# Attention on one core: the last of the four row scatters of each unit is issued one step later, between the weighted exponentials and the weighted values on GpSimd

## The chip, the cores and the metric

The kernel runs on one core of one Trainium2 chip. The metric is the device time of one execution in microseconds. The time before is the median of three runs.

## The reference

One transformer layer on 4 x 1024 rows of 256 numbers: layer norm, windowed attention (16 heads of 16, a window of 7 neighbouring rows), layer norm and residual, then a mixture of 8 experts of which each row takes 2, layer norm and residual. Cut to what matters:

```
scores = einsum('bhld,bhlwd->bhlw', Q, Kw) / sqrt(DH)
attn = softmax(scores, axis=-1)
fw = attn * conn                     # conn: a softmax over the window, per head
fw = fw / (fw.sum(axis=-1) + 1e-09)
out = einsum('bhlw,bhlwd->bhld', fw, Vw) @ wo.T + bo
x = x + layernorm(out)
...
raw_gate = softmax(layernorm(x) @ gate)
topk_scores, topk_idx = top_k(raw_gate, 2)
...                                  # relu(x @ W1[e] + b1) @ W2[e] + b2, weighed by the gate
```

## The kernel before, in words

The 4096 rows lie as 32 tiles of 128 rows (`NT` = 32). The attention works through 16 units of `C` = 2 tiles (`NU` = 16). Every engine has its own list of stages with a lag each, and `run_steps` (L44) writes them out: in step t an engine runs, in the order of its list, the stage of lag n on unit t - n. On GpSimd `reuse` is `NU`, so all steps are unrolled and every unit number is a constant. Engines are tied together by semaphores alone; an instruction that waits holds up all that stand behind it on its engine.

The stages of one step t that the change and the prediction touch, by engine:

- GpSimd, in this order: `weigh_exp` (L834, lag 6) multiplies the exponentials by the connectivity weights, `rstd3` (L810 to L821, lag 8, four small instructions for the second layer norm), `values` (L712, lag 6, two large multiplications of 128x1792 into `wval`), `rstd2` (L810 to L821, lag 7, the first layer norm), `scatter` (L850, lag 10). `values` of a unit waits for `fw`, the finished weights.
- VectorE: `multiply` and `reduce_heads` (L984, L996, lag 6) make the scores, `largest_score` and `lower` (L1002, L1008) subtract the largest, `residual`, `stats3`, `moments3` (lag 8) come next, then, in every second step, `pick(0)` (L1098, waits for the router's logits) or `place(0)` (L1137, waits for TensorE's count of pairs). Behind these stand `sums` (L1016, waits for `weigh_exp`), `denominator` (L1024), `invert` (L1031) and `attention_weights` (L1036, makes `fw`), with more small steps of `pick` or `place` in between. In the next step `multiply` follows.
- ScalarE: `expo` (L1330, lag 6) makes the exponentials, `shift_x` (L1343, lag 8) waits for `rstd2`, `norm3` (L1350, lag 9) for `rstd3`, `evac_logits` (L1374, lag 9), `w2_high` (L1360, lag 13, waits until the scatters of a group have landed).
- TensorE: `window_sum` (L1455, lag 7, one step later on its list, so the unit whose `values` have just been made) sums the window, in two halves with the transposes of `turn_x2` (L733) in between, then `logits` (L1486), `count_pairs` (L1496), `out_product` (L1469), and while there are rows left to project, `qkv_then` (L1428) and `turn_x`.

The scatter: a group is two units, that is `G` = 4 tiles. For each tile of a group, an indirect DMA writes its 128 rows to the list of the row's first expert and, a second one, to that of its second expert. An odd unit sends the four tiles of its group to their first experts, the next even unit sends the same four to their second experts. So each unit from 1 on issues four indirect DMAs from the GpSimd queue, and after the last step `send` issues the last four: 64 in all. `place(3)` (L1153) writes the slots of a group, after it has waited for the scatters of the group two before, which used the same buffer.

Behind the attention stands the experts' stage, a loop over 39 tiles of 256 rows. Its loads wait on SyncE for all 64 scatters (L400).

Of the kernel before, what the change touches and what calls it, by code (L numbers as in the profile page):

```python
# [36 lines left out]
def need(eng, sem, count):  # L37

    if isinstance(count, int) and count <= 0:
        return  # L40
    eng.wait_ge(sem, count)


def run_steps(eng, n, stages, unroll=2, reuse=2):  # L44

    first = min(lag for lag, _ in stages)
    stages = [(lag - first, stage) for lag, stage in stages]
    most = max(lag for lag, _ in stages)  # L50

    def step(t, at, edge):
        for lag, stage in stages:
            if not edge or 0 <= t - lag < n:
                stage(t - lag, (at - lag) % unroll)

    start = -(-(most + reuse) // unroll) * unroll
    turns = max(0, (n - start) // unroll)
    if turns < 2:
        start, turns = n + most, 0  # L60
    for t in range(start):
        step(t, t % unroll, True)
    if turns:
        with eng.Fori(0, turns) as i:
            for at in range(unroll):
                step(unroll * i + (start + at), at, False)
        for t in range(start + unroll * turns, n + most):
            step(t, t % unroll, True)


def build(nc, x, wqkvT, woT, bo, cw1, cb1, cw2, cb2, cw3, cb3, gate, w1, b1, w2, b2, consts, out):
# [8 lines left out]
    WH = WIN * H  # L80
    KC = D // P
    E, _, F = w1.shape
    FC = F // P
    TOPK = E // 4
# [11 lines left out]
    NU = NT // C  # L96
    GROUP = NT // 4
    G = 2 * C
# [7 lines left out]
    with ExitStack() as top:  # L106
# [30 lines left out]
        def apart(eng, *waits):  # L137


            waits = [(s, n if isinstance(n, int) else eng.to_reg(n)) for s, n in waits]  # L140
            eng.wait_ge(s_const, 16)
            for s, n in waits:
                need(eng, s, n)
# [563 lines left out]
        def weighted(eng, on, u, c, lo, hi):  # L707

            eng.wait_ge(s_fw, u + 1)
            need(eng, s_ws, C * u + c - 1)  # L710
            n = (hi - lo) * H
            return on.tensor_tensor(  # L712
                wval[:, c, lo * D:hi * D].rearrange("p (a d) -> p a d", d=DH),
                fw[:, c, lo * H:hi * H].rearrange("p (a o) -> p a o", o=1).to_broadcast([P, n, DH]),
                V[:, ds((u * C + c + lo) * D, (hi - lo) * D)].rearrange("p (a d) -> p a d", d=DH),
                ALU.mult)
# [65 lines left out]
        @block.gpsimd  # L782
        def _(pool):


            number = dict(allow_small_or_imprecise_dtypes=True)
            nc.gpsimd.iota(past[:, :], [[P, BLOCKS * TILES]], base=0, channel_multiplier=0,
                           **number).then_inc(s_iota, 1)
            nc.gpsimd.iota(Q[:, :, D], [[1, NT]], base=0, channel_multiplier=NT,
                           **number).then_inc(s_iota, 1)  # L790
            nc.gpsimd.iota(fill[:, D:D + 1], [[1, 1]], base=N, channel_multiplier=1,
                           **number).then_inc(s_iota, 1)

            pool.wait_ge(s_const, 16)
            for i, n in enumerate((3, 0, 1, 2)):
                r = slice(n * GROUP, (n + 1) * GROUP)
                pool.wait_ge(s_mom0, 7 * i + 7)
                nc.gpsimd.tensor_tensor(ln0[:, 1, r], ln1s[:, 4, r], halves.to_broadcast([P, GROUP]),
                                        ALU.pow).then_inc(s_rstd0, 1)
                pool.wait_ge(s_rstd0, i + 1)  # L800
                nc.gpsimd.tensor_tensor(ln0[:, 0, r], ln1s[:, 0, r], ln0[:, 1, r],
                                        ALU.mult).then_inc(s_nm0, 1)

            def rstd(m, u, used):

                var = lmv[m][:, :, 1]
                mean = lmv[m][:, :, 0]
                pair = lambda a: a.to_broadcast([P, C])
                pool.wait_ge(s_lmv[m], C * u + C)
                nc.gpsimd.tensor_tensor(lve[m][:, :], var, pair(epss), ALU.add).then_inc(s_lve[m], 1)  # L810
                need(pool, s_lnm[m], u)
                nc.gpsimd.tensor_tensor(lneg[m][:, :], mean, pair(minus),
                                        ALU.mult).then_inc(s_lneg[m], 1)
                pool.wait_ge(s_lve[m], u + 1)
                for sem_, n in used:
                    need(pool, sem_, n)
                nc.gpsimd.tensor_tensor(lrs[m][:, :], lve[m][:, :], pair(halves),
                                        ALU.pow).then_inc(s_lrs[m], 1)
                pool.wait_ge(s_lneg[m], u + 1)
                pool.wait_ge(s_lrs[m], u + 1)  # L820
                nc.gpsimd.tensor_tensor(lnm[m][:, :], lneg[m][:, :], lrs[m][:, :],  # L821
                                        ALU.mult).then_inc(s_lnm[m], 1)

            def rstd2(u, k):
                rstd(0, u, ((s_x1, C * u),))

            def rstd3(u, k):
                rstd(1, u, ((s_xn2, u),))

            def weigh_exp(u, k):  # L830
                pool.wait_ge(s_exp, u + 1)
                need(pool, s_zs, u)
                need(pool, s_fw, u)
                nc.gpsimd.tensor_tensor(ew[:, 1], ew[:, 0],  # L834
                                        conn[:, :].rearrange("p (o a) -> p o a", o=1)
                                        .to_broadcast([P, C, WH]), ALU.mult).then_inc(s_wt, 1)

            def values(u, k):
                pool.wait_ge(s_vs, u + 4)
                if isinstance(u, int) and u == 0:  # L840
                    pool.wait_ge(s_vhalo[0], 16 * HALVES * B)
                if not (isinstance(u, int) and u < NU // 4):
                    pool.wait_ge(s_vhalo[1], 16 * HALVES * B)
                for c in range(C):
                    weighted(pool, nc.gpsimd, u, c, 0, WIN).then_inc(s_wv, 1)

            def send(u, g, n):

                for i in range(G):
                    nc.gpsimd.indirect_dma_start(  # L850
                        rows_in, bass.IndirectOffsetOnAxis(ap=slots[:, g, n, i:i + 1], axis=0),
                        Q[:, ds((u - 1) * C + i, 1), :].rearrange("p o d -> p (o d)"),
                        None).then_inc(s_scat[g], 16)

            def scatter(u, k):
                if k % 2 == 1:
                    apart(pool, (s_slots, u + 1), (s_first, u + 1), (s_xn2, u + 1))
                    send(u, k // 2, 0)
                elif not (isinstance(u, int) and u == 0):
                    send(u - 1, (k // 2 + 1) % 2, 1)  # L860

            pool.wait_ge(s_cn, 15)
            run_steps(pool, NU, [(6, weigh_exp), (8, rstd3), (6, values), (7, rstd2),
                                 (10, scatter)], 4, NU)
            send(NU - 1, (NU // 2 + 1) % 2, 1)
            stage5_pool(pool)


# [697 lines left out]
```

## Time and profile before

| | us |
|---|---|
| median of 3 runs (lowest, highest) | 665.66 (665.2, 666.22) |
| the profiled execution: its own time | 665.96 |
| its span, first to last instruction | 664.1 |
| GpSimd busy (share of the span) | 343.0 (52%) |
| TensorE busy | 531.9 (80%) |
| VectorE busy | 469.1 (71%) |
| ScalarE busy | 331.7 (50%) |

The times of the rows below count from the start of the span. The attention with its 16 units takes about the first half of the span, the experts the second. A bracket behind a row is the time for which the engine sat idle before it, and the instruction that ended the idle time. PE is TensorE, PEld its weight loads, DVE is VectorE, ACT is ScalarE, POOL is GpSimd, SP is SyncE.

### The profile page before, as it was taken

To read this page: it belongs to the slowest core of one execution; us is meant where nothing else is said; L and a number is where in the kernel's file an instruction comes from. 1 tells how busy PE (TensorE), PEld (TensorE's weight loads), DVE (VectorE), ACT (ScalarE), POOL (GpSimd) and SP (SyncE) were. 2 spreads that over 40 slices of the span, in tenths; PEclk is the share of its full clock that TensorE was granted. 3 is DMA by queue.
4 is the path that set the end of the run, shared out by engine and by line. 5 is a ranking of instruction groups with operands and counts; after the bars stand their busy time and mean duration, and the time that the engine had idled before them with its cause. 6 is when DMAs were issued, how large, how long until landed. Compare 5 with 4: busy or idle time off the path is not lost.

```text
span 664.1 us, 13523 instructions
## 1 busy us (share of the span) xinstructions
PE 531.9 (80%) x3870; PEld 495.5 (75%) x3871; DVE 469.1 (71%) x1062; ACT 331.7 (50%) x637; POOL 343.0 (52%) x370
## 2 busy tenths in 40 slices
PE   7996999999989866767404999999999999998000
PEld 2775889999888756667303999999999999997000
DVE  6559787888888888883576676676666666664493
ACT  1462344444444322222322777676776767763393
POOL 2204556578878787878670124334343343434294
PEclk9797999999999978877655999999999999999555
DMA  9336101112122222122164223232222322311893
GB/s 318 48 66 167 33 32 34 33 56 65 65 64 65 64 64 65 63 65 66 57 192 110 55 76 97 65 95 83 76 95 63 95 80 79 95 48 65 299 347 129
DMA packets 38811, 62.00 MB, mean 93 GB/s; under 512 B 9397, under 2 KB 27728, under 8 KB 38256
## 3 DMA queue, kind: packets, MB, share of 16 engines
q1 hardware_dynamic: 30144, 41.21, 21.2%
q0 software_dynamic: 6816, 18.69, 7.7%
q10 hardware_dynamic: 1808, 1.58, 0.9%
q8 instruction: 21, 0.34, 0.2%
q14 instruction: 22, 0.18, 0.1%
HBM read 33.10 MB, written 26.83 MB: 90 GB/s over the span
## 4 chain that ended last, share of the span: by engine, by line
PE 53%; POOL 20%; issue 11%; DVE 5%; DMA 5%; ACT 4%; SPq 1%; POOLq 0%; DVEq 0%; ACTq 0%
POOL wval L712 8%; POOL rows_in L850 8%; PE psC L687 6%; PE psC L688 6%; PE psC L692 6%; PE psA L1428 5%; PE psC L1455 5%; PE psA L668 3%; PE psA L669 3%; PE psA L670 3%; PE psB L669 3%; PE psB L668 3%; PE psB L670 3%; PE psT L637 3%; PE psC L1428 2%
## 5 line engine op out<-in xcount | busy, mean ns | idle before, releaser
L595 POOL DMA_INDIRECT rows_back<-ysb,xid x78 | 93.5, 1199 | 172.3 <-DVE xid L543 159.2
L1455 PE MATMUL psC<-con,wval 128*128 128x128 f32 x896 | 114.4, 290 | 30.6 <-POOL wval L712 30.6
L1455 PEld LDWEIGHTS psC<-con,wval 128*128 128x128 f32 x896 | 111.2, 205 | 33.5 <-issue 33.4
L712 POOL TENSOR_TENSOR wval<-fw,V 128x1792 f32<-128x1792 f32 x32 | 103.2, 3245 | 25.5 <-DVE fw L1036 24.1
L687 PE MATMUL psC<-w2l,hTh 128*128 x312 | 84.0, 302 | 0.0
L688 PE MATMUL psC<-w2h,hTh 128*128 x312 | 77.4, 282 | 0.0
L850 POOL DMA_INDIRECT rows_in<-Q,slots x64 | 64.1, 1002 | 23.6 <-issue 23.3
L524 DVE TENSOR_TENSOR w1l<-w1r,w1h 128x1024 fp32r<-128x1024 f32 x39 | 47.8, 1225 | 31.2 <-issue 30.4
L984 DVE TENSOR_TENSOR prod<-psB,K 128x1792 f32<-128x1792 f32 x32 | 64.3, 2014 | 6.4 <-ACT psB L1323 5.3
L996 DVE TENSOR_REDUCE raw<-prod 128x112 f32<-128x1792 f32 x32 | 63.2, 1999 | 0.0
L687 PEld LDWEIGHTS psC<-w2l,hTh 128*128 128x128 f32 x312 | 59.6, 191 | 0.0
L688 PEld LDWEIGHTS psC<-w2h,hTh 128*128 128x128 f32 x312 | 59.1, 189 | 0.0
L692 PE MATMUL psC<-w2h,hTl 128*128 x312 | 49.8, 282 | 0.0
L1428 PE MATMUL psA<-wqkv,early 128*128 128x256 f32 x208 | 49.4, 393 | 0.0
L668 PE MATMUL psA<-xgh,w1l 128*128 128x256 f32 x160 | 47.6, 298 | 0.1
L455 ACT CAST w1h<-w1r 128x1024 fp32r x39 | 41.0, 1051 | 10.6 <-issue 10.2
L1343 ACT ACTIVATE xm<-xs,ln_shift 128x256 f32<-128x256 f32 x32 | 14.5, 502 | 63.4 <-POOL ln_shift L821 63.4
L552 DVE TENSOR_TENSOR hTl<-K,hTh 128x512 fp32r<-128x512 f32 x39 | 27.0, 692 | 27.0 <-ACT hTh L470 27.0
L669 PE MATMUL psA<-xgh,w1h 128*128 128x256 f32 x160 | 46.0, 288 | 0.0
L670 PE MATMUL psA<-xgl,w1h 128*128 128x256 f32 x160 | 45.9, 287 | 0.0
L1428 PEld LDWEIGHTS psA<-wqkv,early 128*128 128x128 f32 x208 | 41.0, 199 | 5.9
L668 PE MATMUL psB<-xgh,w1l 128*128 128x256 f32 x152 | 44.3, 292 | 0.0
(215 smaller groups left out, 1291.2 us busy)
## 6 DMA issues: line engine op xcount, KB each, us to landing
xg<-rows_in SPq DMA_DIRECT2D x39, 258.0 KB, 2.7
yp<-rows_back SPq DMA_DIRECT2D x16, 512.0 KB, 5.0
xs<-in_x SPq DMA_DIRECT2D x4, 1024.0 KB, 11.4
w1r<-in_w SPq DMA_DIRECT2D x8, 512.0 KB, 3.7
w2r<-in_w SPq DMA_DIRECT2D x8, 512.0 KB
out_x<-fin SPq DMA_DIRECT2D x8, 512.0 KB, 3.3
rows_in<-fill SPq DMA_DIRECT2D x11, 258.0 KB, 5.3
rows_back<-ysb,xid POOLq DMA_INDIRECT x78, 2.4
```

The lines of the kernel that those rows point to most:

```text
L595: nc.gpsimd.indirect_dma_start(rows_back, bass.IndirectOffsetOnAxis(ap=xid[:, k, b:b + 1], axis=0), ysb[:, k, b, :], None).then_inc(s_yst[ ...
L668: nc.tensor.matmul(bank, w1l[:, k, w], xgh[:, k, c, :], start=(c == 0), stop=False)
L669: nc.tensor.matmul(bank, w1h[:, k, w], xgh[:, k, c, :], start=False, stop=False)
L670: mm = nc.tensor.matmul(bank, w1h[:, k, w], xgl[:, k, c, :], start=False, stop=(c == KC - 1))
L687: nc.tensor.matmul(bank, hTh[:, k, f, rows], w2l[:, w], start=False, stop=False)
L688: nc.tensor.matmul(bank, hTh[:, k, f, rows], w2h[:, w], start=False, stop=False)
L692: mm = nc.tensor.matmul(bank, hTl[:, k, f, rows], w2h[:, ds(e * EW + f * D, D)], start=False, stop=(f == FC - 1))
L712: return on.tensor_tensor(wval[:, c, lo * D:hi * D].rearrange("p (a d) -> p a d", d=DH), fw[:, c, lo * H:hi * H].rearrange("p (a o) -> p a ...
L850: nc.gpsimd.indirect_dma_start(rows_in, bass.IndirectOffsetOnAxis(ap=slots[:, g, n, i:i + 1], axis=0), Q[:, ds((u - 1) * C + i, 1), :].rea ...
L984: nc.vector.tensor_tensor(prod[:, c, :].rearrange("p (w d) -> p w d", w=WIN), psQd[:, c * D:(c + 1) * D].rearrange("p (o d) -> p o d", o=1 ...
L1428: mm = nc.tensor.matmul(bank[:, c * D:(c + 1) * D], lhsT[:, c, i, :], wqkv[:, i, n * D:(n + 1) * D], start=(i == 0), stop=(i == KC - 1))
L1455: mm = nc.tensor.matmul(psW[:, (i * C + c) * P:(i * C + c + 1) * P], wval[:, c, w * D + i * P:w * D + (i + 1) * P], ident, start=(w == 0), ...
```

## The change

`send` takes the list of tiles to send, and `scatter` becomes a maker of two stages. One, with lag 10 and at its old place at the end of the step, sends tiles 0 to 2 of a group (the waits of an odd unit stand in front of it, as before). The other, with lag 11, sends tile 3; it stands in GpSimd's list between `rstd3` and `values`, so the fourth scatter of unit u is issued in the step after that of its other three. It has no waits of its own. The closing `send` still issues four. Nothing else changes.

```
-            def send(u, g, n):
-
-                for i in range(G):
+            def send(u, g, n, some):
+
+                for i in some:
                     nc.gpsimd.indirect_dma_start(
...
-            def scatter(u, k):
-                if k % 2 == 1:
-                    apart(pool, (s_slots, u + 1), (s_first, u + 1), (s_xn2, u + 1))
-                    send(u, k // 2, 0)
-                elif not (isinstance(u, int) and u == 0):
-                    send(u - 1, (k // 2 + 1) % 2, 1)
+            def scatter(some):
+                def stage(u, k):
+                    if k % 2 == 1:
+                        if 0 in some:
+                            apart(pool, (s_slots, u + 1), (s_first, u + 1), (s_xn2, u + 1))
+                        send(u, k // 2, 0, some)
+                    elif not (isinstance(u, int) and u == 0):
+                        send(u - 1, (k // 2 + 1) % 2, 1, some)
+                return stage
 
             pool.wait_ge(s_cn, 15)
-            run_steps(pool, NU, [(6, weigh_exp), (8, rstd3), (6, values), (7, rstd2),
-                                 (10, scatter)], 4, NU)
-            send(NU - 1, (NU // 2 + 1) % 2, 1)
+            run_steps(pool, NU, [(6, weigh_exp), (8, rstd3), (11, scatter(range(G - 1, G))),
+                                 (6, values), (7, rstd2), (10, scatter(range(G - 1)))], 4, NU)
+            send(NU - 1, (NU // 2 + 1) % 2, 1, range(G))
```

## Rows read from the trace of the kernel before

**Rows 1.** The page: the chain that ended last, by engine and by line

```profile
PE 53%; POOL 20%; issue 11%; DVE 5%; DMA 5%; ACT 4%; SPq 1%; POOLq 0%; DVEq 0%; ACTq 0%
POOL wval L712 8%; POOL rows_in L850 8%; PE psC L687 6%; PE psC L688 6%; PE psC L692 6%; PE psA L1428 5%; PE psC L1455 5%; PE psA L668 3%; PE psA L669 3%; PE psA L670 3%; PE psB L669 3%; PE psB L668 3%; PE psB L670 3%; PE psT L637 3%; PE psC L1428 2%
```

**Rows 2.** Who waited for whom: us in total, times, longest us

```profile
POOL wval L712 <- DVE fw L1036: 24.1, 14, 4.2
```

**Rows 3.** GpSimd in order of time (start, us, instruction, idle before)

```profile
152.64 6.45 POOL L712 TENSOR_TENSOR wval<-fw,V 128x1792 f32<-128x1792 f32 x2 [1.58 <-DVE fw L1036]
...
160.88 1.06 POOL L850 DMA_INDIRECT rows_in<-Q,slots  x1 [0.49 <-issue]
...
168.81 6.45 POOL L712 TENSOR_TENSOR wval<-fw,V 128x1792 f32<-128x1792 f32 x2 [1.01 <-DVE fw L1036]
...
181.09 0.96 POOL L850 DMA_INDIRECT rows_in<-Q,slots  x1 [0.30 <-issue]
182.06 0.68 POOL L834 TENSOR_TENSOR ew<-ew,early 128x224 f32<-128x224 f32 x1
...
186.07 6.45 POOL L712 TENSOR_TENSOR wval<-fw,V 128x1792 f32<-128x1792 f32 x2 [2.03 <-DVE fw L1036]
...
302.11 6.44 POOL L712 TENSOR_TENSOR wval<-fw,V 128x1792 f32<-128x1792 f32 x2 [1.01 <-DVE fw L1036]
```

**Rows 4.** VectorE in order of time: the sums, and what stands before two of them

```profile
149.78 0.92 DVE L1016 TENSOR_REDUCE zs<-ew 128x64 f32<-128x448 f32 x1 [0.98 <-POOL ew L834]
...
199.88 0.91 DVE L1016 TENSOR_REDUCE zs<-ew 128x64 f32<-128x448 f32 x1 [1.32 <-POOL ew L834]
...
249.69 0.91 DVE L1016 TENSOR_REDUCE zs<-ew 128x64 f32<-128x448 f32 x1 [0.78 <-POOL ew L834]
...
266.55 0.92 DVE L1016 TENSOR_REDUCE zs<-ew 128x64 f32<-128x448 f32 x1 [0.90 <-POOL ew L834]
...
282.05 0.19 DVE L1098 TENSOR_REDUCE gmax<-lgt  x1 [1.62 <-ACT lgt L1374]
282.87 0.92 DVE L1016 TENSOR_REDUCE zs<-ew 128x64 f32<-128x448 f32 x1 [0.64 <-POOL ew L834]
...
299.10 0.19 DVE L1137 TENSOR_TENSOR gpos<-psT,base 128x32 f32<-128x32 f32 x1 [0.79 <-PE psT L1498]
299.75 0.91 DVE L1016 TENSOR_REDUCE zs<-ew 128x64 f32<-128x448 f32 x1 [0.47 <-POOL ew L834]
```

**Rows 5.** TensorE in order of time: two projections, one window sum

```profile
150.46 3.62 PE L1428 MATMUL psA<-wqkv,early 128*128 128x256 f32 x16
...
165.96 3.62 PE L1428 MATMUL psA<-wqkv,early 128*128 128x256 f32 x16
...
239.08 4.80 PE L1455 MATMUL psC<-con,wval 128*128 128x128 f32 x28 [6.00 <-POOL wval L712]
```

**Rows 6.** GpSimd in order of time, behind the last values

```profile
319.14 0.67 POOL L810 TENSOR_TENSOR ln_var<-ln_moments,con 128x2 f32<-128x2 f32 x1 [2.43 <-DVE ln_moments L1051]
...
326.38 0.21 POOL L810 TENSOR_TENSOR ln_var<-ln_moments,con 128x2 f32<-128x2 f32 x1
...
339.02 0.96 POOL L850 DMA_INDIRECT rows_in<-Q,slots  x1 [0.74 <-issue]
...
346.62 1.21 POOL L850 DMA_INDIRECT rows_in<-Q,slots  x1 [0.30 <-issue]
348.14 1.97 POOL L850 DMA_INDIRECT rows_in<-Q,slots  x1 [0.30 <-issue]
```

**Rows 7.** VectorE in order of time, behind the last values

```profile
325.31 0.25 DVE L1051 BATCH_NORM_AGGREGATE ln_moments<-ln_stats 128x2 f32<-128x6 f32 x2
...
345.77 8.04 DVE L721 TENSOR_TENSOR w2l<-w2r,w2h 128x1024 fp32r<-128x1024 f32 x7
```

**Rows 8.** GpSimd in order of time: one scatter beside the row of Rows 9

```profile
195.66 0.96 POOL L850 DMA_INDIRECT rows_in<-Q,slots  x1 [0.31 <-issue]
```

**Rows 9.** VectorE in order of time: an operation with two inputs in SBUF

```profile
195.85 0.39 DVE L1008 TENSOR_TENSOR low_s<-raw,top_s 128x224 f32<-128x224 f32 x1
```

## The prediction

> **What bounds the kernel now.** I read the page's chain first. Over the whole span TensorE holds more than half of it, but GpSimd holds 20%, and two of its lines alone, `values` L712 and the scatter L850, 8% each [rows 1]. Taken in order of time, that chain runs on GpSimd through most of the second half of the attention: values, small steps, four scatters, `weigh_exp`, values again. The next view is who waited for whom: GpSimd idles before L712 for `fw`, 24.1 us in 14 waits [rows 2]. So GpSimd's order of work sets the length of a step, and within it there is one hole, in front of the values. GpSimd's own order of time shows both sides of it. `weigh_exp` follows the fourth scatter without a gap (181.09 + 0.96 against 182.06), and the hole alternates: 1.01 us in the step that ends at 168.81, 2.03 in the one that ends at 186.07 [rows 3]. The step is long when VectorE has `pick` stages between the sums and `fw`, short when it has `place` stages.
>
> From 152.64 to 302.11 ten starts of values follow each other, units 6 to 15 [rows 3]. In each of these ten steps the change takes one scatter away from in front of `weigh_exp` and puts one into the hole.
>
> **The cost, part by part.** (a) Removed from between the values and `weigh_exp`: a scatter that follows another one, 0.30 + 0.96 = 1.26 us (the scatter at 181.09) [rows 3]. This shortens the way to `weigh_exp`, hence to `fw`.
>
> (b) Added in the hole: a scatter that follows a small operation. Such a one is the first of each unit; without waits in front it takes 0.49 + 1.06 = 1.55 us (at 160.88) [rows 3]. The trace has no scatter at the new place. Bounds: 1.26 us as above from below, and 0.49 + 1.97 = 2.46 from above, with the longest scatter there is [rows 6]. I take 1.55, as its neighbour is of the same kind, `ln_shift`. In a long step it fits: 1.55 against a hole of 1.58 to 2.03, so all of (a) is won, 1.26. In a short step it overruns the hole by 1.55 - 1.01 = 0.54, a little more with hand-over, 0.56: 1.26 - 0.56 = 0.70 is won.
>
> (c) What can be late next. `weigh_exp` earlier by 1.26 is worth nothing unless VectorE is ready for the sums. Its idle time before the sums is the room [rows 4]. At 149.78 it is 0.98. For the five steps after that the smallest is 1.32, so 1.26 fits, barely. In the last four it is 0.78, 0.90, 0.64 and 0.47, because something else has just been waited for: the logits through ScalarE at 282.05, the pair count at 299.10 [rows 4]. These go through TensorE, which by then has no projection left, stands idle for 6.00 us and then needs 4.80 us for the first half of a window sum [rows 5]. That is a loop of its own, from values through window sum, logits, `pick(0)`, sums and `fw` back to values, and the scatter is not in it.
>
> So each step wins the smaller of its room and of (a) less (b):
> - unit 6: 0.98 (room)
> - units 7 to 11: 0.70, 1.26, 0.70, 1.26, 0.70
> - unit 12: 0.78 (room); unit 13: 0.70; unit 14: 0.64 (room); unit 15: 0.47 (room)
>
> The sum is 8.2 us at the start of the last values. TensorE's own pace allows it: with a projection a step takes it 165.96 - 150.46 = 15.5 us [rows 5], where a pair of steps, 33.43 from 152.64 to 186.07 [rows 3], shrinks to 31.5, 15.7 each.
>
> (d) Behind the last values. The next wait is `rstd2` of the last unit at 319.14, for VectorE's moments, which come from the last values through TensorE [rows 6]; it moves by 8.2. In front of it nothing of the scatter shows, in either order. From there on GpSimd has the same 20 scatters as before. One moves from before the last `rstd3` (326.38) to behind it. That `rstd3` found its moments ready at 325.56 [rows 6, 7], so it and all VectorE does after it gain 0.8, but the scatters, which run nearly without a hole (0.74 at 339.02) up to the last at 348.14, gain nothing: the added one takes up the 0.8 and the hole. The experts' loads wait for the 64th scatter. Something is lost instead: the last two scatters take 1.21 and 1.97 instead of 0.96, beside VectorE's L721 which begins at 345.77 [rows 6, 7]. If L721 starts 0.8 earlier against them, one more scatter is stretched. Bounds 0 and 1.0 (one scatter at 1.97 for 0.96); I take 0.5.
>
> (e) At nothing: the program text and its waits. The wait in front of an odd unit stays with tile 0, in the step before, so tile 3 never waits. A later scatter could hold `place(3)`, which reuses its buffer four steps later, and ScalarE's `w2_high`, a step later. Both have a step, some 15 us, of cover; without it each would cost what the scatter is late, 1.5 us, every second step. SyncE's queue waits for scatters only at the end. GpSimd's queue gets as many DMAs, in the same order.
>
> Sum: 8.2 - 0.5 = 7.7. The profiled execution took 665.96 around its span of 664.1, so 658.3; the median of the runs lies 0.30 lower: 658.0.
>
> **A rule against the change.** A scatter ran from 195.66 to 196.62, and VectorE's L1008, with both inputs in SBUF, began and ended inside it in 0.39 us [rows 8, 9]: it wasn't held up. The Trainium skill, SBUF — State Buffer, section Who interferes with whom, says that a VectorE operation with two SBUF inputs and a GpSimd one that reads SBUF take turns on a shared port, the later one waiting out the whole of the earlier. Rows 8 and 9 speak against this for a scatter.
>
> **The rivals.**
> 1. *The scatter holds up `fw`.* `fw` L1036 reads two SBUF tiles, as the `pick` stages before it do. Were they held behind the scatter, `fw` would come later by at most the scatter's length, 1.06 us, in the five long steps (in short steps the values wait for the scatter in any case): 8.2 - 5.3 - 0.5 = 2.4, so 663.3 at worst. Rows 8 and 9 are against it. This is what the skill's rule would do here. Chance 0.04.
> 2. *VectorE and TensorE become the bound everywhere*, as in the last four steps, or the scatter costs more than 1.55. With the room of those four (mean 0.70, and 0.5 in short steps) in all ten: 6.0 - 0.5, so 660.2. With 2.46 for each scatter a short step loses 0.19 and a long one wins 0.83: 3.2 - 0.5, so 663.0. For it: the margins at 199.88 (1.32 against 1.26) and of TensorE (15.5 against 15.7) are thin. Against: the scatters inside the attention all take about 1 us. Chance 0.17.
> 3. *It is all won.* The new scatter fits the short hole as well, and the last four steps find VectorE ready since TensorE idles less and starts faster: 10 x 1.26 = 12.6, less 0.5, so about 653.6. Against: 0.30 + 0.96 already overruns 1.01. Chance 0.09.
> 4. *Slower.* The place is the hole; the mechanism, a scatter that waits there until VectorE has finished the product L984, which starts right behind `fw`. With a price P for the scatter, a short step gains 1.26 - (P - 1.01), a long one 1.26 - (P - 2.03): the pair comes out even at P = 2.78. One product, about 2 us, on top of 1.55 makes 3.55, so a short step loses 1.28, a long one 0.26, all ten 7.7: 673.4. The longest scatter, 0.49 + 1.97, stays below the turning point. Chance 0.04.
> 5. *It does nothing.* If GpSimd were not the bound, and `fw` came when it comes whatever `weigh_exp` does, the time stays at 665.7. Against: the sums start on `weigh_exp` in each step [rows 4]. Chance 0.04.
>
> **How the numbers follow.** The forecast has the remaining 0.62; by the bounds of (b) and (d) its own range is 656.3 to 659.8. The range to 8 in 10 takes in most of rival 2 above and part of rival 3 below: 654.5 to 661.5. What it leaves out is rivals 1, 4 and 5, the dear end of 2 and the far end of 3, some 0.20. Faster by over 0.2% (1.3 us, about what a measurement of this kernel can tell from no change): 0.62 + 0.04 + 0.17 + 0.09 = 0.92; same 0.04; slower 0.04.
>
> **What the changed profile would show.** A scatter between `ln_shift` and each L712 from unit 6 on, about 1.06 us long and 0.49 behind it; three behind `rstd2`. The wait of L712 for `fw` falls from 24.1 us to below 10, with none in short steps. The starts of units 6 and 15 lie 149.5 us apart less 7.2, so near 142.3. VectorE's idle time before the sums shrinks to nearly nothing, and from unit 12 on `pick(0)` and `place(0)` are followed at once by the sums. The last scatter starts some 8 us earlier. I'd be wrong if the new scatter took over 2 us, if L1036 or L984 got longer beside it, or if the gain were gone again between the last values and the first load of the experts.

## The result, and the profile after

| | median us (lowest to highest, runs) |
|---|---|
| before | 665.43 (664.65 to 666.22, 4) |
| changed | 659.31 (658.84 to 660.08, 4) |

The ratio is 0.9909, with an interval of 0.9892 to 0.9926: 6.1 us less. The profiled execution took 659.11 around a span of 657.2.

The page of the changed kernel: the chain that ended last.

```profile
PE 62%; POOL 17%; issue 9%; DVE 5%; DMA 3%; ACT 2%; SPq 0%; DVEq 0%; POOLq 0%; ACTq 0%
PE psC L1458 11%; POOL wval L712 6%; PE psC L687 6%; PE psC L692 6%; PE psC L688 6%; PE psA L1431 5%; POOL rows_in L850 5%; PE psA L668 3%; PE psA L669 3%; PE psA L670 3%; PE psB L669 3%; PE psB L670 3%; PE psB L668 3%; PE psT L637 3%; PE psC L1431 2%
```

Against [rows 1], GpSimd's two lines fell from 8% each to 6% and 5%, and the window sum (L1455 before, L1458 now, as three lines were added) rose from 5% to 11%. A different engine holds part of the attention now. GpSimd in order of time shows where.

```profile
149.42 1.06 POOL L850 DMA_INDIRECT rows_in<-Q,slots  x1 [0.48 <-issue]
151.06 6.45 POOL L712 TENSOR_TENSOR wval<-fw,V 128x1792 f32<-128x1792 f32 x2 [0.58 <-DVE fw L1039]
...
165.40 1.06 POOL L850 DMA_INDIRECT rows_in<-Q,slots  x1 [0.49 <-issue]
166.49 6.46 POOL L712 TENSOR_TENSOR wval<-fw,V 128x1792 f32<-128x1792 f32 x2
...
182.53 6.44 POOL L712 TENSOR_TENSOR wval<-fw,V 128x1792 f32<-128x1792 f32 x2 [0.49 <-DVE fw L1039]
...
246.54 6.43 POOL L712 TENSOR_TENSOR wval<-fw,V 128x1792 f32<-128x1792 f32 x2 [1.55 <-DVE fw L1039]
...
280.03 6.43 POOL L712 TENSOR_TENSOR wval<-fw,V 128x1792 f32<-128x1792 f32 x2 [1.93 <-DVE fw L1039]
...
296.36 6.43 POOL L712 TENSOR_TENSOR wval<-fw,V 128x1792 f32<-128x1792 f32 x2 [0.92 <-DVE fw L1039]
```

The moved scatter takes 1.06 us, 0.49 behind `ln_shift`. In a short step (166.49) the values follow it without any idle time; in a long one (182.53) 0.49 us of the hole is left, as in [rows 3] 2.03 - 1.55. But from 246.54 on holes are back, nearly as wide as before: `fw` is late for another reason. The steps, from one start of values to the next, with what the prediction gave each:

| values of unit | before | changed | won | forecast |
|---|---|---|---|---|
| 6 | 17.11 | 16.39 | 0.72 | 0.98 |
| 7 | 16.17 | 15.43 | 0.74 | 0.70 |
| 8 | 17.26 | 16.04 | 1.22 | 1.26 |
| 9 | 16.18 | 15.44 | 0.74 | 0.70 |
| 10 | 17.27 | 16.04 | 1.23 | 1.26 |
| 11 | 16.17 | 15.45 | 0.72 | 0.70 |
| 12 | 17.06 | 17.08 | -0.02 | 0.78 |
| 13 | 16.17 | 16.03 | 0.14 | 0.70 |
| 14 | 17.01 | 17.46 | -0.45 | 0.64 |
| 15 | 16.18 | 16.33 | -0.15 | 0.47 |

Six steps win 5.37 where 5.60 was forecast; the last four lose 0.48 where a gain of 2.59 was. What came last in them, on VectorE in order of time:

```profile
243.34 0.19 DVE L1101 TENSOR_REDUCE gmax<-lgt  x1 [2.41 <-ACT lgt L1377]
243.45 0.94 DVE L1019 TENSOR_REDUCE zs<-ew 128x64 f32<-128x448 f32 x1
...
260.08 0.19 DVE L1140 TENSOR_TENSOR gpos<-psT,base 128x32 f32<-128x32 f32 x1 [1.12 <-PE psT L1501]
260.19 0.91 DVE L1019 TENSOR_REDUCE zs<-ew 128x64 f32<-128x448 f32 x1
```

In the kernel before, the same two waits:

```profile
248.72 0.19 DVE L1098 TENSOR_REDUCE gmax<-lgt  x1 [1.07 <-ACT lgt L1374]
...
265.45 0.19 DVE L1137 TENSOR_TENSOR gpos<-psT,base 128x32 f32<-128x32 f32 x1 [0.29 <-PE psT L1498]
```

The sums have no idle time of their own left, where [rows 4] had 0.78 and 0.90 us of it: VectorE now waits 2.41 us instead of 1.07 for the logits, 1.12 instead of 0.29 for the pair count. Both come through TensorE, whose first half of the window sum got longer:

```profile
232.86 5.64 PE L1458 MATMUL psC<-con,wval 128*128 128x128 f32 x28 [5.36 <-POOL wval L712]
...
265.95 6.14 PE L1458 MATMUL psC<-con,wval 128*128 128x128 f32 x28 [3.66 <-POOL wval L712]
...
299.74 6.31 PE L1458 MATMUL psC<-con,wval 128*128 128x128 f32 x28 [3.66 <-POOL wval L712]
```

For the first of these, [rows 5] had 4.80 behind an idle time of 6.00: here TensorE was idle for less long, and the sum still took longer. The granted clock shows where the time went; this is the view by stretches, the idle one and the window sum behind it (after the busy times of PE, PEld, DVE, ACT and POOL come the clock as a share of 2.4 GHz, the DMA share and GB/s). The changed kernel:

```profile
227.50:232.86 5.36, 0.00 (x2) 0.03 (x1) 4.87 (x13) 1.09 (x2) 4.76 (x5) 0.81 0.07 25
232.86:238.50 5.64, 5.64 (x30) 5.64 (x31) 5.57 (x7) 0.91 (x2) 4.86 (x6) 0.58 0.19 47
```

The kernel before, the same two stretches:

```profile
233.07:239.08 6.01, 0.01 (x2) 0.03 (x1) 5.19 (x13) 1.09 (x2) 4.85 (x7) 0.68 0.06 22
239.08:243.90 4.82, 4.82 (x30) 4.82 (x31) 4.82 (x5) 0.44 (x2) 4.20 (x5) 0.69 0.09 10
```

In both, TensorE stood idle and the clock fell to the lower of its two levels, 1.2 GHz, on the way. In the kernel before more of the slow time lay in the idle stretch (0.68 granted there, 0.69 in the sum); in the changed kernel more of it lay in the sum (0.81 and 0.58). The Trainium skill, TensorE: Matmul & The Clock Gate, section Part 1: The HAM clock gate, says that the clock is halved when TensorE hasn't been busy of late; the rows agree, with 0.58 granted in the sum behind 5.36 us of idleness.

The shorter idle time isn't shown to be the reason. How early in it the clock falls differs from one execution to another: in the last of the experiments below, whose attention is that of the kernel before, the same sum took 6.25 us behind 6.01 of idleness.

Behind the last values, GpSimd in order of time: `rstd2` and `rstd3` of the last unit, and the last two scatters.

```profile
314.01 0.66 POOL L810 TENSOR_TENSOR ln_var<-ln_moments,con 128x2 f32<-128x2 f32 x1 [2.76 <-DVE ln_moments L1054]
...
320.44 0.19 POOL L810 TENSOR_TENSOR ln_var<-ln_moments,con 128x2 f32<-128x2 f32 x1 [0.35 <-DVE ln_moments L1054]
...
342.10 1.97 POOL L850 DMA_INDIRECT rows_in<-Q,slots  x1 [0.30 <-issue]
344.37 1.96 POOL L850 DMA_INDIRECT rows_in<-Q,slots  x1 [0.30 <-issue]
```

Against [rows 6], `rstd2` starts 5.13 us earlier, `rstd3` 5.94 and the last scatter only 3.77. Yet the experts' first transposes start 6.09 earlier. The chain in order of time shows the last scatter and its way to memory. The changed kernel:

```profile
344.37 3.54 DMA rows_in<-Q,slots
```

The kernel before:

```profile
348.14 5.73 DMA rows_in<-Q,slots
```

It landed 3.54 us after its start instead of 5.73.

### The profile page after: what moved, and what is told of

It reads as the page before. It is cut to its first block, busy times and chain, and to the rows that moved or that the text cites. A ratio compares the mean times of both kernels' runs of the same rounds, so it can differ in the third digit from the quotient of the medians.

```text
span 657.2 us, 13523 instructions
## 1 busy us (share of the span) xinstructions
PE 533.4 (81%) x3870; PEld 498.2 (76%) x3871; DVE 469.1 (71%) x1062; ACT 330.8 (50%) x637; POOL 345.8 (53%) x370
## 4 chain that ended last, share of the span: by engine, by line
PE 62%; POOL 17%; issue 9%; DVE 5%; DMA 3%; ACT 2%; SPq 0%; DVEq 0%; POOLq 0%; ACTq 0%
PE psC L1458 11%; POOL wval L712 6%; PE psC L687 6%; PE psC L692 6%; PE psC L688 6%; PE psA L1431 5%; POOL rows_in L850 5%; PE psA L668 3%; PE psA L669 3%; PE psA L670 3%; PE psB L669 3%; PE psB L670 3%; PE psB L668 3%; PE psT L637 3%; PE psC L1431 2%
## 5 line engine op out<-in xcount | busy, mean ns | idle before, releaser
L1458 PE MATMUL psC<-con,wval 128*128 128x128 f32 x896 | 118.3, 296 | 23.0 <-POOL wval L712 23.0
L1458 PEld LDWEIGHTS psC<-con,wval 128*128 128x128 f32 x896 | 115.2, 212 | 25.2 <-issue 25.2
L712 POOL TENSOR_TENSOR wval<-fw,V 128x1792 f32<-128x1792 f32 x32 | 103.1, 3244 | 17.8 <-DVE fw L1039 16.3
L850 POOL DMA_INDIRECT rows_in<-Q,slots x64 | 66.8, 1043 | 25.0 <-issue 24.7
L987 DVE TENSOR_TENSOR prod<-psB,K 128x1792 f32<-128x1792 f32 x32 | 64.3, 2016 | 6.1 <-ACT psB L1326 5.1
```

The lines of the kernel that those rows point to most:

```text
L712: return on.tensor_tensor(wval[:, c, lo * D:hi * D].rearrange("p (a d) -> p a d", d=DH), fw[:, c, lo * H:hi * H].rearrange("p (a o) -> p a ...
L850: nc.gpsimd.indirect_dma_start(rows_in, bass.IndirectOffsetOnAxis(ap=slots[:, g, n, i:i + 1], axis=0), Q[:, ds((u - 1) * C + i, 1), :].rea ...
L987: nc.vector.tensor_tensor(prod[:, c, :].rearrange("p (w d) -> p w d", w=WIN), psQd[:, c * D:(c + 1) * D].rearrange("p (o d) -> p o d", o=1 ...
L1458: mm = nc.tensor.matmul(psW[:, (i * C + c) * P:(i * C + c + 1) * P], wval[:, c, w * D + i * P:w * D + (i + 1) * P], ident, start=(w == 0), ...
```

## The experiments

Each run was timed beside the kernel before on its chip; the medians of before were 664.8 to 665.0.

**Moved for units 1 to 6 only.** The steps of values 6 to 11 get the change, the others not.

```
+                    tiles = some if u <= 6 else (range(G) if 0 in some else ())
...
+                        send(u, k // 2, 0, tiles)
```

> The fourth scatter is moved for units 1 to 6 only (the steps of values 6 to 11); from unit 7 on all four stay at the end of the step. Theory A (the last four steps are set by the way values, window sum, logits or pair count, sums, fw, on which the scatter does not lie): these six steps carry the whole gain, their starts shrink by 5.4 us as in the changed kernel, the last four stay at 16.2 and 17.0 us, and the time is 5 to 6.5 us under the kernel before. Rival B (every moved scatter brings its share, and the last four steps lose it to something else): 6 of 10 shares, about 3.7 us under the kernel before.

Measured: 660.07, ratio 0.9925 (0.9907 to 0.9944), 5.0 us less. The six steps are 5.2 us shorter than before in sum (16.37, 15.65, 16.03, 15.44, 16.04, 15.43), the last four take 66.59 us against 66.42. This is A in the trace; the time alone lies at A's lower edge, and its interval doesn't exclude B.

**Moved from unit 7 on only.**

```
+                    tiles = some if u > 6 else (range(G) if 0 in some else ())
...
+                        send(u, k // 2, 0, tiles)
```

> The fourth scatter is moved only from unit 7 on (the steps of values 12 to 15 and the steps behind them). Theory A: next to nothing, 0 to 1 us under the kernel before, the last four steps no shorter than 0.5 us in sum. Rival B: about 2.4 us under the kernel before.

Measured: 664.54, ratio 0.9986 (0.9975 to 0.9997). The last four steps take 66.13 us against 66.42. So in these steps the moved scatter wins 0.3 us in all in this trace. The time is 0.2 to 1.7 us under the kernel before by its interval, so B with its 2.4 is out. The two halves add up: 0.9925 x 0.9986 = 0.9911, against 0.9909 for the whole.

**The changed kernel with TensorE kept busy.** Ones into a bank that is free by then, in place of the idle time.

```
+            def keep_busy(u, k):
+                if 10 <= u <= 14:
+                    pe.wait_ge(s_qs, NU + 3)
+                    for _ in range(18):
+                        nc.tensor.matmul(psQ[:, :], onesb[:, :], ...)
...
-                               (1, qkv_then), (2, connect)], 2, NU)
+                               (1, qkv_then), (2, connect), (7, keep_busy)], 2, NU)
```

> The changed kernel, with 18 matmuls of ones into an unused bank (nothing reads them) at the end of each of TensorE's steps from the window sum of unit 10 to that of unit 14, where it otherwise stands idle for 4 to 5 us. Theory A: the first half of the window sum, 5.6 to 6.3 us at a granted clock of 0.53 to 0.58, falls to about 3.4 at full clock; the last four steps fall to 15.5 and 16.0 us (3.9 us in sum), and the wait behind the last values by up to 2.7 more: 651 to 655 us. Rival B (GpSimd and VectorE hold these steps whatever TensorE does): 659, as the changed kernel.

Measured: 652.88, ratio 0.9818 (0.9800 to 0.9836), 12 us under the kernel before. TensorE in order of time:

```profile
226.70 4.05 PE L1523 MATMUL psA<-onesb 128*128 128x512 bf16 x18
232.24 3.36 PE L1458 MATMUL psC<-con,wval 128*128 128x128 f32 x28 [1.49 <-POOL wval L712]
```

The same, by stretches:

```profile
232.24:235.60 3.36, 3.36 (x30) 3.36 (x31) 3.36 (x5) 0.00 (x0) 3.36 (x4) 1.00 0.00 0
```

The clock stays at its upper level, the first half of the window sum falls from 5.64 to 3.36 us, and the last four steps take 15.82, 15.44, 15.80 and 15.45: 62.51 in sum, 4.39 less than in the changed kernel. The wait of `rstd2` behind the last values' start falls from 17.65 to 14.94. On VectorE the logits are there before the sums again, which wait for GpSimd:

```profile
240.44 0.18 DVE L1101 TENSOR_REDUCE gmax<-lgt  x1
241.57 0.92 DVE L1019 TENSOR_REDUCE zs<-ew 128x64 f32<-128x448 f32 x1 [0.95 <-POOL ew L834]
```

Against the kernel before, these four steps win 66.42 - 62.51 = 3.91 us, what (a) less (b) gives where nothing else comes last (2 x 1.26 + 2 x 0.70 = 3.92). So TensorE at its lower clock was what kept the change from its effect in them; B is out. This kernel is the fastest of all those run.

**The kernel before with TensorE kept busy.** The same lines in the kernel before.

> The kernel before with the same 18 matmuls in the same steps. Theory A: there the window sum is not the last to arrive, as the sums wait for GpSimd with 0.5 to 0.9 us to spare, so the ten steps stay as they are; only the wait behind the last values gets shorter, by up to 2.5 us: 663 to 665.4. Rival C (a faster TensorE helps by itself, independent of the scatter): as much gained as the changed kernel gains by it, 4 to 6.5 us, so 659 to 661.

Measured: 662.48, ratio 0.9963 (0.9949 to 0.9977), 2.6 us less by the medians. The last four steps take 66.39 us, as before (66.42); `rstd2` comes 14.71 us behind the last values' start instead of 17.03, and this 2.3 is nearly all of it. The ones kept the clock up only in part here: two of the five first halves took 4.81 and 4.99 us, with 0.68 and 0.66 granted, behind idle times of 3.20 and 3.15; the other three took 3.36. VectorE's idle time before the four sums is 1.79, 0.90, 2.26 and 0.74 us, where [rows 4] has 0.78, 0.90, 0.64 and 0.47. C is out. A faster TensorE alone is worth 2.6, the scatter alone 6.1, both together 12: in the last four steps each needs the other.

**A fifth scatter in the hole, none taken away.** The added half of the change alone, in the kernel before. The counts of the scatters' semaphores go from 4 to 5 for each unit.

```
+                nc.gpsimd.indirect_dma_start(
+                    rows_more, bass.IndirectOffsetOnAxis(ap=slots[:, g, n, i:i + 1], axis=0), ...)
...
-            run_steps(pool, NU, [(6, weigh_exp), (8, rstd3), (6, values), (7, rstd2),
+            run_steps(pool, NU, [(6, weigh_exp), (8, rstd3), (11, extra), (6, values), (7, rstd2),
```

> The kernel before with its four scatters at the old place, and a fifth one of the same 128 rows in the hole in front of the values, into a tensor that nothing reads: the added half of the change without the removed half. Theory (the moved scatter costs 1.55 us, and the hole hides 1.0 us of it in a short step, all of it in a long one): short steps 16.17 + 0.56 = 16.7 us, long steps unchanged at 17.0 to 17.3, L1036 and L984 no longer than before. Rival (the scatter holds up the weights or the products on VectorE): long steps longer by 0.5 to 1 us. Behind the last slots one or two more scatters stand in GpSimd's queue: if the last scatter sets the start of the experts, this comes 1.3 to 2.5 us later after the slots than the 19.4 us of before; if the fills of the list tails set it, it stays at 19.4.

Measured in the steps: five short ones of 16.66 to 16.71 us, 0.51 longer than before; five long ones of 17.06 to 17.30, longer by 0.05 on average. GpSimd in order of time, a short and a long one:

```profile
167.99 1.06 POOL L864 DMA_INDIRECT rows_more<-Q,slots  x1 [0.40 <-issue]
169.08 6.46 POOL L713 TENSOR_TENSOR wval<-fw,V 128x1792 f32<-128x1792 f32 x2
...
184.82 1.06 POOL L864 DMA_INDIRECT rows_more<-Q,slots  x1 [0.48 <-issue]
186.38 6.44 POOL L713 TENSOR_TENSOR wval<-fw,V 128x1792 f32<-128x1792 f32 x2 [0.50 <-DVE fw L1051]
```

So of the 1.5 us that the scatter takes the hole hides 1.0 in a short step and all in a long one. `fw` takes 404 ns on average, against 390 without it, the product on VectorE 2016 against 2014: neither waits for the scatter. Only in short steps, where `fw` runs inside a scatter, it takes 0.43 to 0.44 us, and there the values wait for the scatter in any case. The time, 675.03 (ratio 1.0145), is longer for what comes behind the last values: there the first transposes of the experts come 25.5 us behind the last slots instead of 19.4. My 1.3 to 2.5 was too little, as 13 scatters are still to be issued there against 8, three of the five more being extra ones, and some are stretched to 1.97 us.

**Two scatters in the hole**, with TensorE kept busy.

```
-            run_steps(pool, NU, [(6, weigh_exp), (8, rstd3), (11, scatter(range(G - 1, G))),
-                                 (6, values), (7, rstd2), (10, scatter(range(G - 1)))], 4, NU)
+            run_steps(pool, NU, [(6, weigh_exp), (8, rstd3), (11, scatter(range(G - 2, G))),
+                                 (6, values), (7, rstd2), (10, scatter(range(G - 2)))], 4, NU)
```

> The changed kernel with busy TensorE, and two scatters of four in the hole instead of one. Theory (with one moved, GpSimd is without a hole in short steps, so where a scatter stands no longer matters there; in long steps 0.3 to 0.5 us of hole are left): short steps stay at 15.45 us, long ones fall from 15.8 or 16.05 to no less than 15.5; 0.5 to 2 us under the kernel with one moved. Rival (each scatter in the hole is worth some 0.7 us whatever stands there): short steps 14.7, some 7 us less.

Measured: 658.78, ratio 0.9907 (0.9888 to 0.9926), 5.9 us more than with one moved. The theory missed, and so did its rival. Three long steps do fall, to 15.55 and 15.73, but that of unit 14 rises to 16.38 and the short ones to 16.24 and more; in the two traces the ten steps lose 4.2 us, and the stretch from the last values to the experts 2.3. GpSimd in order of time:

```profile
226.49 0.19 POOL L810 TENSOR_TENSOR ln_var<-ln_moments,con 128x2 f32<-128x2 f32 x1 [0.72 <-DVE ln_moments L1054]
...
228.33 1.12 POOL L850 DMA_INDIRECT rows_in<-Q,slots  x1 [0.49 <-issue]
229.76 0.96 POOL L850 DMA_INDIRECT rows_in<-Q,slots  x1 [0.30 <-issue]
230.73 6.46 POOL L712 TENSOR_TENSOR wval<-fw,V 128x1792 f32<-128x1792 f32 x2
```

GpSimd comes so early that `rstd3`, which stands in front of the scatters, must wait for VectorE, and both scatters then lie between VectorE's moments and the values. Work in a hole is free only while the engine with the hole sets the step.

**Busy to the end, and busy to the last logits.** Ones also in front of the last logits (10 matmuls for unit 14, 3 for unit 15) and of unit 15's transposes (12), and 4 at the end of the step of its window sum; in the first of the two runs also in front of the last counts, and 76 ahead of the experts.

```
+                if u == 14: ones(10)
...
+            ones(76)
```

> The changed kernel with busy TensorE, and more such matmuls of ones behind the last values: in front of the last transposes, logits and counts, and for some 16 us ahead of the experts' stage. Theory (what runs at half the clock there is on the path): transposes and logits of the last units at full clock give 1 to 2 us, the first matmuls of the experts 1 to 2 us more: 2 to 4 us under the kernel with busy TensorE alone. Rival (the fills and loads set this stretch): no change. If the clock falls while the ones run, they take up to 33 us and the kernel gets slower by up to 13.

> The changed kernel with busy TensorE, and ones in front of the last two units' transposes and logits as well, none in front of the last counts nor ahead of the experts. Theory: the last transposes and logits, 1.1 and 1.9 us at half the clock, fall by up to 1.3 us, so 0.5 to 1.5 us under the kernel with busy TensorE alone. Rival: the waits around them take it up, no change.

Measured: 653.43 (ratio 0.9820, 0.9800 to 0.9839) and 654.40 (ratio 0.9842, 0.9828 to 0.9855), neither faster than 652.88. In the second the last slots come 31.7 us behind the last values' start instead of 32.9, as expected, but the experts 53.4 instead of 52.2: VectorE's L721, now earlier too, stands beside one more of the last scatters, three of which take 1.97 us. The rival holds there, GpSimd's queue being last. In the first, the ones themselves ran at the low level for a time and were late; by stretches:

```profile
319.40:325.30 5.90, 5.90 (x16) 2.04 (x17) 2.36 (x13) 1.13 (x2) 4.38 (x6) 0.50 0.27 98
325.50:342.00 16.50, 16.50 (x80) 7.24 (x76) 14.06 (x37) 2.60 (x5) 10.40 (x10) 1.00 0.78 210
342.00:345.84 3.84, 0.00 (x1) 0.03 (x1) 1.52 (x2) 1.05 (x1) 0.00 (x0) 0.99 0.42 82
345.84:350.00 4.16, 3.67 (x15) 2.90 (x16) 2.42 (x3) 2.12 (x3) 0.00 (x0) 0.50 0.59 178
```

**Fills behind the scatters**, in the kernel before: SyncE and ScalarE wait for all 64 scatters before they fill the tails of the lists.

```
+            for n in range(2):
+                sp.wait_ge(s_scat[n], 16 * TOPK * NT // 2)
             end_lists(sp, s_tail[0], 0, E // 2)
```

> The kernel before, with the eight fills of the list tails issued only after all 64 scatters have landed. Theory (in the kernel before the last scatter starts 9.9 us after the last slots, but lands 5.7 us after its start as the fills occupy the DMA engines at that time): without the fills beside it, it lands 2.5 to 3.6 us after its start; the experts start later, by the fills that now stand in a row behind the scatters, some 5 to 12 us. Rival (the landing of the last scatter is late for another reason, as VectorE's work beside it): it lands 5 to 6 us after its start here too.

One execution: 673.34. The chain in order of time:

```profile
348.53 2.50 DMA rows_in<-Q,slots
```

The last scatter lands 2.50 us after its start, not 5.73. This alone doesn't tell what held it up in the kernel before: ScalarE's wait put off VectorE's L721 too, to 358.11, so the scatter now stands beside neither, and it takes 0.96 us on GpSimd instead of 1.97. The other traces part the two. In nine of them (all but the one with a fifth scatter) the last scatter stands beside L721 and takes 1.96 or 1.97 us. It lands 4.93 to 5.73 us after its start where the last fill was issued 4.0 to 4.1 us before it (the kernel before, also with busy TensorE; the change for units 1 to 6 only; busy to the end), and 3.48 to 3.55 us where 6.3 to 8.6 lie between (the changed kernel and four others). So L721 goes with 1.0 us, on GpSimd, and the fills with the 1.4 to 2.2 us by which the landing takes longer than 3.5.

This run shows one thing more. Up to the fills it is the kernel before, and the steps of values 6 to 11 take 100.26 us, as there (100.16). But its last four take 68.08 instead of 66.42, VectorE's sums find no idle time in them, and the first halves of the window sums take 5.96 to 6.31 us. TensorE in order of time, the first of them:

```profile
238.99 6.25 PE L1457 MATMUL psC<-con,wval 128*128 128x128 f32 x28 [6.01 <-POOL wval L712]
```

And the same one in the run that moves the scatter from unit 7 on, before any is moved there:

```profile
240.49 5.25 PE L1459 MATMUL psC<-con,wval 128*128 128x128 f32 x28 [6.01 <-POOL wval L712]
```

With [rows 5] that is 4.80, 5.25 and 6.25 us for the same work behind the same idle time. The idle stretch had 0.68, 0.76 and 0.94 of the clock, the sum 0.69, 0.62 and 0.52.

## Why the prediction came out as it did

**What bounds the kernel** was right for the first six steps: GpSimd, with a hole in front of the values. The fifth scatter and the steps' table show (a) and (b) in their sizes: 1.55 forecast, 0.49 + 1.06 measured, 0.70 and 1.26 won forecast, 0.72 to 0.74 and 1.22 to 1.23 measured (units 7 to 11). Rivals 1 and 4 are out: the scatter took 1.06 us, and `fw` inside one 0.43 to 0.46 us in the changed kernel against 0.39, only in short steps, where it costs nothing. Unit 6 won 0.72 instead of 0.98, as VectorE still idled for 0.24 us before its sums.

**Step (c), the room of the last four steps, failed.** It read the room off one execution of the kernel before, as if TensorE's part of the loop had a fixed length. It named the loop and the 4.80 us, but not that this length hangs on the clock after TensorE's own idle time. The sum took 5.64 to 6.14 us in the steps to unit 15, and 2.59 forecast became -0.48. The busy TensorE shows the cause: with the clock up, the same four steps win 3.91 against the kernel before, more than forecast, since the room was no longer short. That the shorter step made the sum slower isn't shown: the run with the fills last takes 5.96 to 6.31 us for it without any moved scatter. Against its four steps, 68.08, the 66.90 of the changed kernel would be a gain. What makes the clock fall earlier in one execution than in another stays open. Rival 2 had the right mechanism for these steps; rival 3 hoped that a TensorE that idles less would start faster, and it started slower.

**Step (d), behind the last values, had the wrong sign.** `rstd2` moved by 5.13 us: the steps won 4.89, the last window sum, 6.31 us instead of 5.68, took 0.62 back, and 0.86 is where this execution was ahead before the first moved scatter. `rstd3` did gain the 0.8 and the last scatter did lose, 1.36 us instead of the 0.5 (and over the bound of 1.0). But the loss cost nothing: in the kernel before the last scatter, once issued, landed late beside the fills. I had followed it to its issue and not to its landing. So 0.96 us were won from `rstd2` to the experts, 0.34 from the last values on, where 0.5 was to be lost.

**Sum.** From the start of values 5 to the first transposes of the experts the profiled kernels differ by 4.89 - 0.62 + 0.96 = 5.23 us, forecast 7.7. The two executions as a whole differ by 6.85, as 0.86 lie ahead of the first moved scatter and some 0.8 behind the experts' start, where the change touches nothing; the medians differ by 6.1. So the range held, but that the forecast of 658.0 came within 1.3 us of 659.31 is in part luck: (c) was too high by 3.1, and (d) and differences that the change doesn't make gave some of it back. The upper end of the forecast's own range, 659.8, doesn't follow from its bounds: with 2.46 for each scatter, the room of each step, and 1.0 lost in (d), some 1.5 us are left of the gain, so about 664.

Of the signs, a scatter of 1.06 us stands in front of each values, without a wait behind it in the first short steps. But GpSimd's wait for `fw` fell from 24.1 to 16.3 us and not below 10, and the starts of units 6 and 15 lie 145.3 us apart and not 142.3: both are step (c) again.

## What to carry to other kernels

A hole in front of a wait hides work only while the engine that has the hole sets the step; move one piece, and look again who is last before moving the next. Room read off one execution can be that execution's own: behind the same idle time TensorE's part took 4.80 us in one and 6.25 in another, and a few matmuls that nobody reads, which kept its clock up, were worth as much again as the change. Follow a DMA to its landing and not to its issue, and see what else is in flight then.

## What was not expected of the hardware

The same 28 matmuls behind the same 6.0 us of idleness took 4.80, 5.25 and 6.25 us in three executions with the same code up to there, as the low level of the clock lay differently over the two stretches. Gaps of 1.4 to 2.0 us between full steps left the clock at 1.00; behind gaps of 3.2 us, in the kernel before with busy TensorE, it was at 0.66 and 0.68 in the sum. After 16.5 us of matmuls at full clock, 3.84 us of idleness, in which the granted clock still read 0.99, were followed by matmuls at 0.50. And scatters, which took 0.96 us beside most of VectorE's work, took up to 1.97 beside its L721, while `fw` inside a scatter took 0.46 us at most instead of 0.39.
